# Low parts of an operand subtracted on GpSimd instead of VectorE, and thirteen fp32 tiles computed in three fp32r passes, in a four-layer graph network

## The diff under test

In half-sweeps 0 to 11 the low part of each group of the x operand is subtracted by GpSimd instead of VectorE; in half-sweeps 12 and 13 it stays on VectorE. The high part stays on ScalarE. Of the eighteen plain fp32 tiles in half-sweeps 0 to 11, thirteen leave `WHOLE` and are done in three passes.

```diff
-WHOLE = [(), (1, 8, 9, 10), (7, 10), (4,), (), (4, 7), (4,),
-         (), (4,), (4, 7, 9), (5, 9), (2, 4), range(PEELED), (3, 4, 7, 9)]
+WHOLE = [(), (8, 10), (7,), (), (), (4,), (),
+         (), (), (7,), (), (), range(PEELED), (3, 4, 7, 9)]
...
 # VectorE
                 for t in range(PEELED):
-                    if (s, t // GROUP) in sx_no and t % GROUP == 0:
+                    if s == LAST + 1 and (s, t // GROUP) in sx_no and t % GROUP == 0:
                         split_group(t // GROUP)
...
                     for t in range(PEELED, PEELED + BODY):
-                        if t % GROUP == 0:
+                        if s >= LAST and t % GROUP == 0:
                             split_group(t // GROUP, i)
...
 # GpSimd
+            pool.wait_ge(setup_g, 4)
+            def split_group(s, g, i=0):
+
+                n, src = sx_no[s, g], SWEEPS[s][2]
+                pool.wait_ge(sx_hi, n + 1 + (BODY // GROUP) * i)
+                nc.gpsimd.tensor_tensor(split_x[:, n % 2, :, 1, :], operand[src][:, bass.ds(GROUP * g + BODY * i, GROUP), :],
+                                        split_x[:, n % 2, :, 0, :].bitcast(F32), ALU.subtract).then_inc(sx_lo, 1)
+
+            for s in range(LAST):
+                for g in range(PEELED // GROUP):
+                    if (s, g) in sx_no:
+                        split_group(s, g)
+                with pool.Fori(0, LOOPS) as i:
+                    for g in range(PEELED // GROUP, (PEELED + BODY) // GROUP):
+                        split_group(s, g, i)
```

## The computation

```python
h = relu(layernorm(x)); x = x + L0(h, adj)     # adj @ xt once
h = relu(layernorm(x)); x = x + L1(h, adj)     # adj @ h, then adj @ x1
h = relu(layernorm(x)); x = x + L2(h, adj)     # A_norm @ X @ W_in + A.T_norm @ X @ W_out
h = relu(layernorm(x)); x = x + L3(h, adj)     # adj @ x, distances z @ z.T, top 4 of each row, adj @ x again
```

## Baseline

| what | before |
|---|---|
| time, median of 3 | 1833.33 us (1831.38 to 1835.13) |
| profiled execution, span | 1834.5 us |
| PE busy | 1641.8 us, 89% |
| DVE busy | 1494.4 us, 81% |
| ACT busy | 1214.9 us, 66% |
| POOL busy | 197.6 us, 11%, nearly all after 1,490 us |
| DMA | 463 MB, 252 GB/s over the span |

### Its profile

The page is one execution under the profiler, slowest core; times in us unless marked ns, Lnnn a source line. Parts: engine busy times, 40 slices in busy tenths (PEclk is TensorE's granted clock), DMA queues, the critical chain, the costliest instruction groups (busy, mean ns, idle before and its releaser), DMA issues.

```text
span 1834.5 us, 21153 instructions
## 1 busy us (share of the span) xinstructions
PE 1641.8 (89%) x6904; PEld 1259.7 (69%) x6904; DVE 1494.4 (81%) x1302; ACT 1214.9 (66%) x1348; POOL 197.6 (11%) x155
## 2 busy tenths in 40 slices
PE   3399898999999999999999999998889999785786
PEld 2277676777887777787776777775667667463565
DVE  7787888878888888888887888876999999674565
ACT  6678877777777778777667776755545555374564
POOL 0000000000000000000000000000000000288884
PEclk8699999999999999999999999998999999898988
DMA  5298895989797989998888888952001221586684
GB/s 176 93 351 340 318 379 211 372 297 379 277 382 293 379 304 355 333 378 325 332 316 315 327 301 319 347 201 92 1 6 52 78 77 51 180 304 215 216 288 137
DMA packets 76603, 463.08 MB, mean 252 GB/s; under 512 B 9328, under 2 KB 18928, under 8 KB 22000
## 3 DMA queue, kind: packets, MB, share of 16 engines
q1 hardware_dynamic: 72432, 453.73, 66.9%
q0 software_dynamic: 4096, 8.40, 1.4%
HBM read 457.90 MB, written 4.19 MB: 252 GB/s over the span
## 4 chain that ended last, share of the span: by engine, by line
PE 55%; DVE 15%; POOL 8%; DMA 8%; ACT 7%; issue 6%; SPq 1%; ACTq 0%; DVEq 0%; POOLq 0%
PE ps L1314 40%; POOL operand L1180 8%; DVE lo L836 5%; DMA raw<-adj_t 5%; ACT hi L604 3%; PE ps L1273 2%; PE ps L1207 2%; PE ps L1276 2%; PE ps L1274 2%; PE ps L1275 2%; DVE top L1091 2%; PE ps L1257 2%; DMA operand<-rows,near_at 2%; DVE top_at L1094 1%; ACT operand L532 1%
## 5 line engine op out<-in xcount | busy, mean ns | idle before, releaser
L836 DVE TENSOR_TENSOR lo<-raw,hi 128x2048 fp32r<-128x2048 f32 x393 | 898.5, 2291 | 190.1 <-PE ps L1314 112.7
L1314 PE MATMUL ps<-hi,split_x 128*128 128x512 f32 x3280 | 826.1, 395 | 0.0
L1314 PEld LDWEIGHTS ps<-hi,split_x 128*128 128x128 f32 x3280 | 626.0, 191 | 137.4
L604 ACT CAST hi<-raw 128x2048 fp32r<-128x2048 f32 x274 | 520.9, 1911 | 190.3 <-DMA raw<-adj_t 174.6
L1314 PE MATMUL ps<-lo,split_x 128*128 128x512 f32 x1640 | 470.0, 409 | 125.5 <-DVE lo L836 76.2
L1314 PEld LDWEIGHTS ps<-lo,split_x 128*128 128x128 f32 x1640 | 293.7, 191 | 239.4 <-issue 94.0
L601 ACT ACTIVATE hi<-raw 128x2048 fp32r<-128x2048 f32 x123 | 235.7, 1917 | 70.1 <-DMA raw<-adj 35.1
L1180 POOL DMA_INDIRECT operand<-rows,near_at x128 | 185.6, 1450 | 135.2 <-DMA rows<-operand 96.5
L1153 POOL CAST split_x<-hi 128x512 fp32r (+1 forms) x16 | 9.3, 612 | 1345.5 <-DVE hi L1038 1242.2
L1273 PE MATMUL ps<-lo,two_rows 128*128 128x512 f32 x256 | 110.8, 433 | 26.9 <-ACT work L713 18.7
L713 ACT ACTIVATE operand<-ps,neg_sq 128x1024 f32<-128x1024 f32 x64 | 71.2, 1117 | 95.9 <-PE ps L1276 88.7
(11 more groups left out here) (204 smaller groups left out, 1117.2 us busy)
## 6 DMA issues: line engine op xcount, KB each, us to landing
raw<-adj_t SPq DMA_DIRECT2D x357, 1024.0 KB, 5.5
raw<-adj SPq DMA_DIRECT2D x64, 1024.0 KB, 5.3
kept<-adj_t SPq DMA_DIRECT2D x5, 1024.0 KB, 8.4
rows<-operand SPq DMA_DIRECT2D x8, 256.0 KB, 2.5
operand<-rows,near_at POOLq DMA_INDIRECT x128
out<-res SPq DMA_DIRECT2D x8, 256.0 KB, 4.8
weight_ident<-eye SPq DMA_DIRECT2D x1, 64.0 KB, 7.0
weight_ball<-w_ball_t SPq DMA_DIRECT2D x1, 64.0 KB, 3.9
```

What stands on the lines that cost most here:

```text
L604: nc.scalar.copy(hi[:, n % HI, :], tile).then_inc(hi_ready, 1)
L836: nc.vector.tensor_tensor(lo[:, n % LO, :], loaded(s, t), hi[:, n_hi % HI, :].bitcast(F32), ALU.subtract).then_inc(lo_ready, 1)
L1314: ins = nc.tensor.matmul(ps[:, 4 * half + b, :], w, tile[:, b * BANK:(b + 1) * BANK], start=(t == 0 and j == 0), stop=True, skip_group_che ...
```

## Expected

From 80 to 1,230 us TensorE's own passes were taken as the bound. To 1833 us came 29 us for exclusion, less 9 us for the tiles and 8 us for transfers: 1845 us, range 1815 to 1866 us.

## Timing with the edit

The edit cost 3.8% of the run time.

The changed kernel took 1903.43 us (median of 4 runs, 1900.25 to 1909.57) against 1832.45 us before: ratio 1.0378, 95% interval 1.0352 to 1.0404, so 65 to 74 us slower.

The account below looks back on a forecast made before the run.

Parts of the forecast that it names:

- 29 us for exclusion: Half-sweeps 0 to 11: GpSimd and VectorE can't read SBUF together; 0.3 us of each of 96 subtractions reaches TensorE, 29 us.
- 9 us for the tiles: Half-sweeps 0 to 11: thirteen plain tiles done in three passes gain 0.71 us each on TensorE, 9 us.
- 8 us for transfers: Transfers catch up while TensorE stands, which gives back 8 us.
- TensorE is bound by its own passes: 80 to 1,230 us: three-pass tiles follow at 2.72 us, a low part takes VectorE 2.29 us, so 0.43 us are spare.
- The subtraction moves off VectorE: Half-sweeps 0 to 11: VectorE gives up 96 subtractions of 0.686 us, 66 us, and takes 13 low parts, 30 us.
- GpSimd's result comes early enough: GpSimd's subtractions start about a group ahead of use, once ScalarE has written the high part; their own latency costs little.

## Afterwards

### Why the prediction was wrong

The forecast was 1845 us in a range of 1815 to 1866 us, slower by 12 us. The direction was right, and the measured 1903.4 us lies outside the range. The main cause of the loss is that GpSimd's subtraction and VectorE's two-operand instructions can't run at the same time: with GpSimd writing zeros in place of subtracting, and all else as changed, the kernel took 1853.4 us, so 52 of the 69 us hang on GpSimd's reading. (69 us is the measured ratio of 1.0378 on a kernel of 1835 us, the scale of all differences here.) Filling is also shorter than subtracting, 0.53 against 1.26 us, and no longer write was run; but VectorE's low parts alone took 49 us more beside the subtraction, and none was longer beside the filling than 2.33 us. The 17 us that are left are the cost of the thirteen tiles less what VectorE's relief brings.

The forecast was added up as 29 us for exclusion, less 9 us for the tiles, less 8 us for transfers: 12 us. Measured were 52 us for exclusion and 25 us for the tiles, less 8 us for VectorE's relief: 69 us. So the term of the tiles was off by 34 us, that of exclusion by 23 us, and that of the transfers by 8 us; the relief, for which this sum had no term, takes 8 us back.

- **TensorE is bound by its own passes, and a three-pass tile leaves VectorE 0.43 us.** Right for the stretches without an epilogue: in the changed kernel two tiles still follow each other at 2.72 us (247.31 to 250.03 us) where GpSimd isn't in the way, and the next one at 3.58 us where it is. It was a poor guide to the stretches with an epilogue, where the thirteen tiles lie.
- **Thirteen tiles done in three passes gain 0.71 us each, 9 us.** This step failed, with the wrong sign. With only the thirteen tiles changed the kernel took 25 us more (17 to 32). TensorE was spared the 9 us, but stood idle 20 us longer and worked some 15 us slower, which fits the 31 us more that its clock stood at the lower level. A plain tile gave TensorE 3.4 us of work that needs nothing from VectorE, and in four half-sweeps, which lost 20 us, such tiles lie where VectorE has blocks of 3 to 10 us of epilogue in program order ahead of its next low part. In three passes the tile's own low part comes ahead of that block as well, and has to wait for a buffer. With tile 10 of half-sweep 2 in three passes, TensorE's wait there went from 2.60 to 8.08 us, and it came back at a granted clock of 0.51. With seven of the tiles changed alone, those in half-sweeps 1, 2, 10 and 11, the kernel took 17 us more (11 to 23). The six tiles elsewhere cost less, 0.8 us each by the trace; why is not shown. The prediction named the 13 low parts on top of full epilogues, but put no time on them.
- **The subtraction moves off VectorE, 66 us for 30 us.** The sums are right, and worth little: from the kernel with only the tiles changed to the one in which GpSimd merely writes, the relief brings about 8 us, with intervals that overlap. That a subtraction of 0.686 us mostly fitted into the spare time of two tiles, 2 x 0.43 us, would explain it; it was not tested by itself.
- **GpSimd's result comes early enough.** Right: TensorE's products waited for it once, at the start, 46.1 us, where they waited 45.5 us for VectorE's before; the weight loads waited for it twice, 5.9 us in all, against 4.8 us before.
- **If the two engines exclude each other, 96 x 0.3 = 29 us.** The mechanism was right, the size was not. The estimate of 1.2 us for GpSimd's instruction was good (1.26 us). But only the excess over the old subtraction was charged, and part of that was let into the spare time of a tile. Measured, exclusion costs 52 us, 0.54 us each. In half-sweeps 0 to 11 of the changed kernel a low part took 2.42 us in the mean instead of 2.29: (2420 - 2291) x 353 + (2415 - 2290) x 24 ns = 49 us for which VectorE was held up in low parts alone, and the end moved by nearly the same. The two low-part buffers leave TensorE one tile of work, so a low part that is 1 us late makes TensorE late: where one took 3.17 us, the tiles followed at 3.58 us and not 2.72. With only the subtractions moved to GpSimd and the tiles left as they were, 43 us of holding up went with 41 us of time. With VectorE keeping all its work and 96 subtractions on GpSimd whose result nobody uses, it was 42 us with 35 us in the median, and 25 us in the execution that was profiled.
- **Transfers catching up give back 8 us.** Nothing of the kind was seen. ScalarE waited 241 us for tiles of the matrix in half-sweeps 0 to 11, and 217 us before. With only the thirteen tiles changed it waited 194 us, so transfers did catch up there, and the end was still 25 us later. In the program the next transfer into a raw buffer waits for the end of the low part, so the transfers start late along with VectorE; the median time from issue to landing went from 5.5 to 6.2 us.

The Trainium skill, "SBUF — State Buffer", section "Who interferes with whom", says that a DVE instruction with two SBUF inputs contends with a GpSimd instruction that reads SBUF, not with one that only writes it. The traces agree on each count: low parts of up to 3.40 us where GpSimd subtracts two tiles, up to 2.74 us where it copies one, and at most 2.33 us where it only fills zeros. The section's rule is that the ports which the two engines share are an exclusive lock. Two cases in the changed kernel show that the second one waits for the first, both ways: at 250 us GpSimd began 0.27 us ahead of a low part, which then took 3.17 us and ended 2.15 us after GpSimd's end; at 239 us GpSimd began 0.29 us behind a low part, took 3.15 us, and ended 1.15 us after the low part's end.

The two parts of the change don't quite add up: 41 us with only the subtractions moved, 25 us with only the tiles changed, 69 us together. The 3 us between lie within the intervals.

### What to carry to other kernels

Before work goes from VectorE to GpSimd, look at what VectorE runs at that moment: if both read their operands from SBUF and VectorE's instruction has two, the two take turns, as here, and the move can cost more than it saves: it puts a longer instruction in VectorE's way, and even one whose result nobody needs costs time. A plain tile, or any work of the bounding engine that needs no helper, may serve as a bridge over a helper's long block; before it is made cheaper, read on the helper's timeline what lies ahead of the next thing it must deliver, and what the cheaper form adds there. Count an engine's delay at nearly full size when its consumer holds only one piece of work in hand.

### What the runs showed of the hardware that was not expected

The wait for the other engine is inside the recorded duration, on either side: VectorE's low part is recorded with up to 3.40 us and GpSimd's subtraction with up to 3.41 us in the changed kernel, where they take 2.29 and 1.26 us undisturbed. So VectorE's busy time rose (1494.4 to 1522.1 us), though it had 36 us less to do in half-sweeps 0 to 11.

GpSimd's subtraction of 128 x 512 took 1.26 us at best from two tiles into fp32r, and 1.04 us at best into fp32 from one constant 128 x 128 tile that it read for both inputs, repeated four times; which of these differences makes it shorter was not separated. Its copy took 0.61 us at best and its memset 0.53 us.

After TensorE had stood still for 8.06 us in the changed kernel, its granted clock was at 0.50 for the next stretch and near full speed within about 4 us (stretches view of the changed kernel; columns: stretch, its length, busy us of PE, PEld, DVE, ACT, POOL, granted clock, DMA share, GB/s):

```profile
330.70:334.00 3.30, 3.25 (x8) 2.61 (x9) 2.54 (x3) 2.99 (x8) 0.00 (x0) 0.50 0.00 0
334.00:340.00 6.00, 6.00 (x27) 4.83 (x26) 4.10 (x2) 6.00 (x9) 0.00 (x0) 0.98 0.68 210
```

In the kernel with only the subtractions moved to GpSimd, where TensorE waited 91 times for a low part but never longer than 3.0 us, every stretch of 100 us from 100 us to the end of half-sweep 11 was at 1.00.
